# A four-layer graph network on one core: count frames of one tile in 22 panels, 34 dense iterations, fp16 pairs gathered, and loops that keep the last iteration and block

## The edit

- The table covers iterations 0 to 33 (272 groups, 1088 tiles; before 280 groups, 1120 tiles). The widths of the frames, 4 to 17, are listed by panel, and a panel has up to 512 columns: 22 panels, where there were 29. The columns of all panels are 10,656, where there were 11,936. Frames of two tiles are written into the code, but no panel uses them.
- Evacuation units in layer 0 number 1580, where there were 1664: width 5 and less now takes two units a pair, where width 5 took one.
- The one-hots of the low part are made by one instruction for a group of four tiles, where there were four. `certify` comes at other places of VectorE's order.
- In layers 1 and 3 the rows gathered are fp16 pairs (256 bytes, as the fp32 rows had), and a group's sum is eight fp16 matmuls, where it was four fp32 ones. 14 iterations are gathered ahead of the loop, where there were 13.
- The last iteration and the last block are left to the loop, in place of iteration 0 and block 0.
- The low half of a pair is no longer scaled, so one VectorE operation in the node part goes; the scale lies in the weights.

```diff
-DENSE_0, DENSE_1 = PER, 36 * PER
+
+PANEL_SHAPES = ((32, 1, 4), (25, 1, 5), (21, 1, 6), (16, 1, 8), (16, 1, 8), (14, 1, 9), (13, 1, 9),
+                (12, 1, 10), (11, 1, 11), (11, 1, 11), (10, 1, 12), (10, 1, 12), (9, 1, 13), (9, 1, 13),
+                (9, 1, 14), (9, 1, 14), (9, 1, 14), (8, 1, 15), (8, 1, 15), (8, 1, 16), (7, 1, 17),
+                (5, 1, 17))
+DENSE_1 = sum(groups for groups, _, _ in PANEL_SHAPES)
+DOUBLE_1 = sum(groups for groups, tiles, _ in PANEL_SHAPES if tiles == 2)
 DENSE_TILES = DENSE_1 * TILES
+FRAMES = DENSE_TILES - DOUBLE_1 * TILES // 2
...
+MOVED_MAX = 512
...
-LOW = 2048.0
-
-
-def frame_width(group):
-    return 5 + group // 24
 
 
 def pieces_per_bank(width):
-    return 4 if width <= 5 else 2 if width <= 10 else 1
+    return 2 if width <= 10 else 1
...
+    for count, tiles, width in PANEL_SHAPES:
+        assert count * TILES // tiles * width <= MOVED_MAX and width <= FRAME_MAX
+        panels.append((first, count, tiles, width, at))
+        at += PIECES * P * count * TILES // tiles * PIECE * width
+        first += count
...
+    h1_table = nc.dram_tensor("h1_table", [NPAD, 2 * D], F16).ap()
...
-    FIRST = DENSE_1 // PER if dense else 1
-    NIT = ITERS - FIRST if linear else 0
+    FIRST = DENSE_1 // PER if dense else 0
+    NIT = ITERS - 1 - FIRST if linear else 0
...
-    for b in range(1, NB if linear else 0):
+    for b in range(NB - 1 if linear else 0):
...
-        msg = [sb(f"msg{g}", [P, TILES, P if layer == 0 else width]) for g in range(PER)]
-        sel = [sb(f"sel{j}", [P, TILES, P]) for j in range(SLOTS)]
+        msg = [sb(f"msg{g}", [P, TILES, 2 * D], F16) if dense else
+               sb(f"msg{g}", [P, TILES, P if layer == 0 else width]) for g in range(PER)]
+        sel = [sb(f"sel{j}", [P, TILES, P], F16 if dense else F32) for j in range(SLOTS)]
...
-            N_PAIRS = (DENSE_1 - DENSE_0) * TILES // 2
+            N_PAIRS = DENSE_TILES // 2
             HOT, STAGES = 3, 2
-            low_hot = [sb(f"low_hot{j}", [P, 2, P], BF16) for j in range(HOT)]
+            low_hot = [sb(f"low_hot{j}", [P, TILES, P], BF16) for j in range(HOT)]
...
+            def shape_of(r):
+                _, _, tiles, fw, _ = panel_of(r // 2)
+                return tiles, fw
+
+            def units_of(r):
+                tiles, fw = shape_of(r)
+                return PIECES // pieces_per_bank(fw) // tiles
...
+            first = load_first(eng) if linear else 0
+            first_block = load_first_block(eng) if linear else 0
...
+                                first + i, min_val=0, max_val=ITERS - 1,
...
+                            first_block + b, min_val=0, max_val=NB - 1,
...
-                    fw, j = frame_width(pair_group(r)), r % HOT
+                    (_, fw), j = shape_of(r), r % HOT
+                    if r % 2 == 0:
+                        k = r // 2
+                        if k >= HOT:
+                            dve.wait_ge(unit_ready, units_before[2 * (k - HOT) + 2])
+                        nc.vector.tensor_tensor(
+                            low_hot[k % HOT][:, :, :],
+                            low_key[:, k * TILES:(k + 1) * TILES].unsqueeze(2).to_broadcast([P, TILES, P]),
...
+                def certify_to(k):
+                    while certs[0] < k:
+                        certify(certs[0])
+                        certs[0] += 1
...
+                def frames_by(k, s):
+                    return (frames_before[k + 1] - frames_before[k]) * s // PIECES
 
                 def add_frames(k, s):
-                    g0, ng, fw, _ = PANELS[k]
-                    each = ng * TILES // PIECES
+                    _, _, _, fw, _ = PANELS[k]
+                    begin, end = frames_by(k, s), frames_by(k, s + 1)
                     dve.wait_ge(combined, k + 1)
-                    for t in range(s * each, (s + 1) * each):
-                        if t % each % LOADED == 0:
-                            count = min(LOADED, (s + 1) * each - t)
+                    for t in range(begin, end):
...
-                        link(nc.vector.scalar_tensor_tensor(out=sq[:, :, :], in0=h[:, :, :], scalar=HIGH,
-                                                            in1=pair[:, :, 0, :], op0=ALU.mult,
-                                                            op1=ALU.subtract))
-                        nc.vector.tensor_scalar(pair[:, :, 1, :], sq[:, :, :], LOW, None,
-                                                ALU.mult).then_inc(pair_low, 1)
+                        nc.vector.scalar_tensor_tensor(out=pair[:, :, 1, :], in0=h[:, :, :], scalar=HIGH,
+                                                       in1=pair[:, :, 0, :], op0=ALU.mult,
+                                                       op1=ALU.subtract).then_inc(pair_low, 1)
...
+                        certify_to((pairs_before[q] - 1) // 2 - 1)
                         for r in range(pairs_before[q], pairs_before[q + 1]):
+                            certify_to((r - 6) // 2)
                             make_hot(r)
...
-                        if q > 0:
-                            while certs < pairs_before[q - 1] // 2:
-                                certify(certs)
-                                certs += 1
                         if q in part_at:
+                            certify_to((pairs_before[q + 1] - 1) // 2 - 1)
...
-                    for u in range(TILES):
-                        lhs = msg[g][:, u, 0:sums]
-                        last = nc.tensor.matmul(sum_ps[g % 2][0:sums, 0:P], lhs, sel[j][:, u, :], start=u == 0,
-                                                stop=u == TILES - 1)
+                    parts = [(u, t * D, t * D + sums) for u in range(TILES) for t in range(2 if dense else 1)]
+                    for n_part, (u, c0, c1) in enumerate(parts):
+                        last = nc.tensor.matmul(sum_ps[g % 2][0:sums, 0:P], msg[g][:, u, c0:c1], sel[j][:, u, :],
+                                                start=n_part == 0, stop=n_part == len(parts) - 1)
```

More of the change, by code:

```diff
@@ L58, with panel_of @@
 HIGH = 4096.0
-LOW = 2048.0
-def frame_width(group):
-    return 5 + group // 24
 def pieces_per_bank(width):
-    return 4 if width <= 5 else 2 if width <= 10 else 1
+    return 2 if width <= 10 else 1
 def make_panels():
[L72 to L79, removed]
+    panels, first, at = [], 0, 0
+    for count, tiles, width in PANEL_SHAPES:
[3 more added lines that the diff above has]
+        first += count
     return panels, at
 PANELS, TABLE = make_panels()
-assert NB % 2 == 0 and GE == 512
+def panel_of(group):
+    return next(panel for panel in PANELS if group < panel[0] + panel[1])
+assert NB % 2 == 0 and GE == 512 and DENSE_1 % PER == 0
 def gnn_program(nc, x, src, dst, edge_attr, edge_type, w_rel, b_rel, w_loop, w_sum, b_sum,
@@ L257, in setup @@
                  + [(frame_key, key_f, c) for c in range(DENSE_CH)]
-                 + [(tile_base, tile_first, c) for c in range(DENSE_CH)])
+                 + [(frame_base, tile_first, c) for c in range(DENSE_CH)])
         def rows_of(c):
@@ L536, in _ @@
                         continue
-                    if to is tile_base:
+                    if to is frame_base:
                         groups = rows_of(c)
-                        nc.scalar.copy(
-                            to[:, c * GE:c * GE + groups * TILES].rearrange("p (g u) -> p u g", u=TILES),
-                            turned_lists[0:1, :, 0:groups]).then_inc(evacuated, 1)
+                        split = min(max(DOUBLE_1 - c * P, 0), groups)
+                        at = c * GE - min(DOUBLE_1, c * P) * TILES // 2
+                        parts = [(at, 0, split, 2), (at + split * TILES // 2, split, groups, 1)]
+                        parts = [part for part in parts if part[1] < part[2]]
+                        for at, g0, g1, tiles in parts:
+                            held = TILES // tiles
+                            last = nc.scalar.copy(
+                                to[:, at:at + (g1 - g0) * held].rearrange("p (g v) -> p v g", v=held),
+                                turned_lists[0:1, ::tiles, g0:g1])
+                        last.then_inc(evacuated, 1)
                         continue
@@ L828, in layer_phase @@
                 ends = min(BLOCK_ENDS[b] * PER, DENSE_1)
-                ready = PIECES * (2 + min(k for k, (g0, ng, _, _) in enumerate(PANELS) if g0 + ng >= ends))
-            if b >= 7:
+                ready = PIECES * (2 + min(k for k, panel in enumerate(PANELS) if panel[0] + panel[1] >= ends))
+            if BLOCK_ENDS[b] * PER > DENSE_1:
                 ready = max(ready, 1 + min(z for z in range(STEPS)
@@ L994, in layer_phase @@
             pairs = sb("pairs", [P, NB, KW * 2 * D], F16)
-            piece = [sb(f"piece{j}", [P, TILES * PER * PIECE * FRAME_MAX], F8) for j in range(RING)]
+            piece = [sb(f"piece{j}", [P, MOVED_MAX * PIECE], F8) for j in range(RING)]
```

(19 more changed lines are left out.)

227 lines of the change are left out of this document (125 added, 102 removed).

## The computation

```python
def _L0(feat, weight, h_bias, loop_weight, src, dst, etype):
    m = jnp.einsum('ni,rio->rno', feat, weight)[etype, src]
    return jax.ops.segment_sum(m, dst, num_segments=12500) + h_bias + feat @ loop_weight
def _L1(feature, src, dst, W, b):
    agg = jax.ops.segment_sum(feature[src], dst, num_segments=12500)
    return jnp.concatenate([feature, agg], axis=1) @ W.T + b
def _L2(nodes, edges, senders, receivers, W1, b1, W2, b2, Wn, bn):
    h = relu(concat([nodes[senders], nodes[receivers], edges], axis=-1) @ W1 + b1)
    agg = segment_sum(h @ W2 + b2, receivers) / jnp.maximum(degree, 1.0)[:, None]
    return agg + nodes @ Wn + bn
def _L3(x, edge_index, edge_attr, W1, b1, W2, b2):
    msg = jnp.concatenate([x[row], edge_attr], axis=1) @ W1 + b1
    return jnp.concatenate([x, segment_sum(msg, col)], axis=1) @ W2 + b2
for layer, args in ...:          # the same src, dst and edge_attr in each
    x = x + layer(jnp.maximum(_layernorm(x), 0.0), *args)
```

## Baseline

| | |
|---|---|
| time, median of 3 runs | 7235.32 us (7233.43 to 7246.47) |
| profiled execution: time, span | 7210.49 us, 7208.6 us |
| busy PE / PEld / DVE / ACT / POOL | 4945.8 / 3226.8 / 2821.1 / 2302.0 / 3853.6 us |
| mean granted TensorE clock | 0.791 of full speed |
| layer 1 and layer 3, first and last panel matmul of layer 3 | layer 1 about 2700 to 3600 us, layer 3 from about 6360 to the end; 6370 to 7137 us |

### One profiled run, no edit

One profiled execution on the slowest core, in us unless ns is written; L12 is line 12 of the kernel. 1 busy time (PEld: TensorE's weight loads), 2 busy tenths in 40 slices (PEclk: granted clock), 3 DMA queues, 4 the chain that ended last, 5 costly groups with the idle time before them and its releaser, 6 DMA issues. The chain is left out here.

```text
span 7208.6 us, 92974 instructions
## 1 busy us (share of the span) xinstructions
PE 4945.8 (69%) x25986; PEld 3226.8 (45%) x25987; DVE 2821.1 (39%) x8077; ACT 2302.0 (32%) x4174; POOL 3853.6 (53%) x4052
## 2 busy tenths in 40 slices
PE   7556656656666666899846666666656666668997
PEld 3233333333333334455535555555545555544554
DVE  6554444434444444555422222222222222245443
ACT  5445555555555540011112222222222222210000
POOL 0566665555555655454336665655555555545552
PEclk8777777776777767999867877777777777779998
DMA  6433333333333334667512222222222222246674
GB/s 235 137 93 96 101 105 92 99 91 96 101 95 101 99 95 153 217 229 244 170 51 64 64 63 60 64 60 61 61 59 60 61 60 58 58 137 222 230 246 144
DMA packets 639087, 817.18 MB, mean 113 GB/s; under 512 B 208021, under 2 KB 531066, under 8 KB 612172
## 3 DMA queue, kind: packets, MB, share of 16 engines
q1 hardware_dynamic: 442170, 601.49, 24.8%
q0 software_dynamic: 128640, 183.27, 11.2%
q10 hardware_dynamic: 67986, 28.96, 1.4%
HBM read 579.27 MB, written 233.12 MB: 113 GB/s over the span
## 5 line engine op out<-in xcount | busy, mean ns | idle before, releaser
L1055 POOL DMA_INDIRECT layer_msg<-snd_table,layer_idx x1565 | 1476.1, 943 | 1271.6 <-issue 440.8
L1731 PE MATMUL layer_sum_ps<-layer_sel,layer_msg 128*97 128x128 f32 (+2 forms) x8064 | 1406.7, 331 | 887.4 <-ACT layer_msg L1263 611.8
L1066 POOL DMA_INDIRECT layer_msg<-rel_table,idx_rel x1533 | 1486.4, 970 | 944.2 <-issue 407.1
L1731 PEld LDWEIGHTS layer_sum_ps<-layer_sel,layer_msg 128*97 128x97 f32 (+2 forms) x8064 | 1250.7, 215 | 1057.3 <-DVE layer_hidden_acc L1462 571.4
L1278 ACT CAST layer_frames<-layer_unit_ps 128x700 fp8e4<-128x700 f32 (+7 forms) x1664 | 1189.3, 760 | 1152.1 <-PE layer_unit_ps L1752 527.2
L1752 PE MATMUL layer_unit_ps<-layer_frame_hot,layer_low_hot 128*128 128x350 bf16 (+7 forms) x3328 | 959.0, 404 | 846.7 <-ACT layer_frames L1278 516.2
L1066 POOL DMA_INDIRECT layer_msg<-h_table,idx_src x826 | 780.8, 945 | 768.8 <-PE layer_sum_ps L1731 404.9
L1768 PE MATMUL layer_panel_ps<-layer_piece,layer_pairs 128*128 128x480 fp8e4 (+9 forms) x5684 | 1125.2, 353 | 91.1 <-issue 57.0
L1752 PEld LDWEIGHTS layer_unit_ps<-layer_frame_hot,layer_low_hot 128*128 128x128 bf16 x3328 | 268.0, 109 | 1411.5 <-issue 638.1
L1768 PEld LDWEIGHTS layer_panel_ps<-layer_piece,layer_pairs 128*128 128x128 f16 x5684 | 543.6, 98 | 614.7 <-issue 151.3
L1528 DVE SCALAR_TENSOR_TENSOR acc<-layer_panel_sums,ordered,acc 64x6 f32 (+11 forms) x2240 | 503.3, 225 | 468.8 <-issue 116.5
(11 more groups left out here) (224 smaller groups left out, 3823.7 us busy)
## 6 DMA issues: line engine op xcount, KB each, us to landing
layer_piece<-counts SPq DMA_DIRECT2D x40, 1500.0 KB
layer_attr<-in_edge_attr_dram SPq DMA_DIRECT2D x790, 64.0 KB
rel_table<-first_rows SPq DMA_DIRECT2D x98, 512.0 KB, 2.7
layer_piece<-counts SPq DMA_DIRECT2D x40, 1200.0 KB
layer_piece<-counts SPq DMA_DIRECT2D x24, 1600.0 KB
layer_piece<-counts SPq DMA_DIRECT2D x24, 1400.0 KB
layer_piece<-counts SPq DMA_DIRECT2D x24, 1300.0 KB
layer_piece<-counts SPq DMA_DIRECT2D x24, 1100.0 KB
```

Of the source, the lines that this page charges most:

```text
L1055: nc.gpsimd.indirect_dma_start(msg[g][:, u, 0:width], None, of, bass.IndirectOffsetOnAxis(ap=idx_slot[g][:, u:u + 1], axis=0),).then_inc(g ...
L1066: nc.gpsimd.indirect_dma_start(msg[g][:, u, 0:width], None, of, bass.IndirectOffsetOnAxis(ap=idx[:, at:at + 1], axis=0),).then_inc(gathere ...
L1731: last = nc.tensor.matmul(sum_ps[g % 2][0:sums, 0:P], lhs, sel[j][:, u, :], start=u == 0, stop=u == TILES - 1)
```

## On the chip

Slower: a run takes 0.61% more time than it did.

| | before | after |
|---|---|---|
| time, median | 7234.56 us (7223.18 to 7246.47, 10 runs) | 7280.09 us (7245.44 to 7294.62, 9 runs) |
| ratio | | 1.0061 (1.0045 to 1.0077): slower by 0.6% |
| profiled execution: time, span, granted clock | 7210.49, 7208.6 us, 0.791 | 7289.06, 7287.2 us, 0.770 |

The page of the kernel after: its span, the busy times, and the two rows that answer to the earlier trace rows.

The account below looks back on a forecast made before the run. Layer 0 was taken as bound by the TensorE-ScalarE exchange, dense layers by panel matmuls, with VectorE's frame adds pacing early narrow panels. Savings of 60 + 2 x 80 = 220 us gave 7015 us, range 6880 to 7140.

Parts of the forecast that it names:

- Layer 0: Units fall by 5% and columns by 11%, 60 to 125 us of evacuation, nearly all on the path; 60 us forecast saved.
- the later `certify`: In layer 0 an even pair's evacuation waits for VectorE's `certify` after add and selection; up to half the gain taken off.
- Dense layers: Layers 1 and 3: panel matmuls and fp16 sums save, early frame adds cost, the end saves; 80 us saved in each.
- panel matmuls: In each dense layer, 562 us of TensorE work, falling by columns, 11%: 60 us saved.
- group sums in fp16: In each dense layer, sums of 135 us fall by perhaps a third in fp16: 40 us saved.
- TensorE's idle time among the panels: In each dense layer, early narrow-frame panels wait longer for VectorE's frame adds, 0.51 us each: 40 us charged.
- behind the last panel: End of each dense layer: 20 adds in the last panel, where 31 followed it, and last block looped; some 20 us saved.
- The way to a slower kernel: Late `certify` stalls ScalarE 0.67 us in 272 groups, 180 us against 60 saved; narrow panels eat dense gains: 7355 us.

## Review

### Why the prediction was wrong

The forecast was 7015 us and faster; the change made the kernel slower, 7280.09 against 7234.56 us.

**The main cause of its being slower is a cost that the forecast didn't have: VectorE's register loads of the frames' columns.** A step, a quarter of a panel, adds as many frames as the panel has groups, and where that number is no multiple of four (25, 21, 14, 13, 11, 10, 9, 7 and 5; before 16, 12 or 8 throughout) most steps begin their loads off a multiple of four words: 42 of a layer's 88. 200 loads take 321.6 us, where 232 took 163.2. With these loads put back on the grid of four words and nothing else changed, the changed kernel takes 7220.19 us, 0.9977 (0.9966 to 0.9987) of the time before: the 60 us are more than what the change lost. The old kernel with its table moved by one word, and nothing else, is 202 us slower. Both directions show the same cause.

**Layer 0, forecast 60 us saved: the number came out, partly by luck.** The stage up to the first panel matmul of layer 1 became 56 us shorter. The forecast had taken off up to half of the gain for the later `certify`. That is a wait in the trace (61 us before, 213 after), but a kernel with `certify` moved forward is only 6 us faster, which is within the noise: ScalarE then waits for other engines instead. So little had to be taken off, and the fewer units, with the one-hots made in one instruction, gave about the lower end of what was forecast for the units alone.

**Dense layers, forecast 80 us saved in each: this step failed.** Layer 1 became 79 us longer and layer 3 55. The terms (profiled executions; the first three and the other work are read among the panels, from the first to the last panel matmul of the layer):

| term | forecast, each layer | measured, layer 1 | measured, layer 3 |
|---|---|---|---|
| panel matmuls | -60 | -36 (563.1 to 527.0) | -31 (562.0 to 530.9) |
| group sums in fp16 | -40 | -43 (116.4 to 73.4) | -43 (115.8 to 72.9) |
| TensorE's idle time among the panels | +40 | +120 (57 to 177) | +108 (62 to 170) |
| behind the last panel | -20 | +26 (141.0 to 167.2) | +12 (71.2 to 83.5) |
| other work of TensorE | 0 | +11 | +9 |
| sum | -80 | +79 | +55 |

The rows are rounded, so that they can miss their sum by one.

- *TensorE's idle time, the largest miss: 148 us over both layers.* The forecast charged 40 us a layer for VectorE in the narrow panels, from the rate of the adds in the old ones, and put the loads at nothing. With loads on the grid the idle time in layer 3 is 143 us, so 27 of the 108 are the loads. With half of the adds of the first seven panels left out as well, it is 97 us, so 46 more hang on the adds. A group's sum waits for VectorE's add of an earlier one, and VectorE first works through the frames of its step, 32 of them in the first panel. This wait was 4.5 us before, 80.1 after, 59.7 with loads on the grid, 3.6 with half the adds. The adds' total didn't grow (252 to 243 us); what grew is their number against the TensorE work beside them: the first seven panels hold 548 frames, where they held 352. What makes up the last 35 us wasn't isolated.
- *Panel matmuls.* 11% fewer columns gave 5.5%, and the traces put the difference on the granted clock (0.87 over the panels of layer 3, 0.96 before), not on the new widths. At the full clock a column takes 0.42 to 0.56 ns, by the width of the frames; adding up the panels of layer 3 with the intervals between matmul starts measured there gives 528 us before and 473 after, 10.5% less. At the lower clock every width takes 0.83 ns a column. 96 of the layer's matmuls started at the lower clock before and 216 after, which costs 11 and 40 us (an estimate from these intervals); layer 1 gives 13 and 39. About half of them lie in the last 430 us, where the clock was 0.91 in place of 1.00. There it isn't mainly due to fp16 (0.92 with fp32 rows in the new panels, 0.98 with fp16 in the old), though in layer 1 fp32 rows raised it from 0.91 to 0.95. Whether the rest comes with the new panels or with the 14 iterations gathered ahead wasn't tested.
- *fp16.* The term itself was right. But the old kernel with the fp16 pairs alone took 0.9965 (0.9949 to 0.998) of its time, about 25 us, where the forecast had 80 for both layers: in its layer 3 the sums fell by 48 us (profiled execution), while TensorE's idle time grew by 22 us and the panel matmuls by 13, with 95 us at the lower clock where there were 55.
- *Behind the last panel.* The forecast took the shorter last panel as 20 us saved. The trace shows five blocks of ScalarE copies and TensorE matmuls behind the last panel matmul of layer 3, where four came before, and each takes about 10 us. By the schedules of the two kernels the block that moved is block 5: it needed the fourth panel from the end, and now needs the last but one. No run tests this.

**The way to a slower kernel** that the prediction named (7355 us: `certify` stalls ScalarE, and narrow panels eat the dense gains) was half right: layer 0 kept its gain, and the dense gains were eaten, by the early adds, as named, and by loads that were not.

The two dense layers came out some 294 us above their forecast: 148 are TensorE's idle time, 79 the ends behind the last panel, 53 the panel matmuls and 20 other work, less 6 from the sums. Of the idle time, experiments show the loads (27 us in layer 3, 29 in layer 1; 60 us of the kernel's time) and the number of early adds; the ends and the clock are read from traces and schedules alone.

### What to carry to other kernels

When a change cuts the work of the busiest engine by making steps larger or uneven, list what the partner engine does in each step, its register loads and other queue work included, and compare the two by step, not by totals. Where a loop reads indices from SBUF into registers, let each load start and end at a multiple of four words; a table that is laid out in steps of odd length loses this without any line of the load being touched. A gain in an engine's busy time is one only as far as the engine doesn't wait for its partner in the same stretch.

### What the runs showed of the hardware

- A register load from SBUF costs by where its words lie. From a multiple of four words it takes about 0.25 us for each full four words (8 words 0.60, 12 words 0.85, 16 words 1.10 us) and nearly as much for each single word behind them (9 words 0.85, 11 words 1.30 us); from elsewhere about 0.22 us for each word (8 words 1.85, 12 words 2.74, 16 words 3.6 us). The Trainium skill, page "DMA: Bandwidth & Descriptors", section "Latency and other measured facts", puts the floor of a `tensor_load` at about 600 ns: eight words on the grid agree (0.593 us at least), while loads of a single word here took 0.30 us in the median (21 loads of `passes`, kernel after), and the measurement decides. The Trainium skill, page "Runtime: NRT & Kernel Launch", section "Instruction fetch mechanics", gives about 200 ns for each register even in bulk, and the page tells it of loads from HBM; the loads from SBUF here come near it off the grid (0.22 us a word) and not on it (0.07 us a word).
- At the full granted clock a panel matmul of 512 columns, frames of width 8, starts every 216 ns; one of 500 columns, frames of width 5, every 281 ns. Widths 9, 11, 13 and 15 (0.46 to 0.48 ns a column) cost more than 8, 10, 12, 14 and 16 (0.42), and width 5 most (0.56). At the lower clock the width made no difference: 512 columns of width 8 started every 427 ns, 500 of width 5 every 417 ns (loads on the grid), 0.83 ns a column.
- Most of the panel stretch before ran at the higher level of TensorE's clock, 2.4 GHz (1.00 in its last 430 us). After, 205 us of the panels of layer 3 ran at the lower one, 1.2 GHz, where it was 55 us before; 75 of them lie in the last 430 us, where TensorE was busy for 86% of the time in place of 96%.
